# Mixture 0: VectorE alone reads PSUM for three of four chunks, and ScalarE makes the high half from SBUF

**Trace summary.** The page is one execution under the profiler, slowest core; times in us unless marked ns, Lnnn a source line. Parts: engine busy times, 40 slices in busy tenths (PEclk is TensorE's granted clock), DMA queues, the critical chain, the costliest instruction groups (busy, mean ns, idle before and its releaser), DMA issues.

```text
span 138.8 us, 3208 instructions; the slowest of 8 cores (136.6 to 138.8 us)
## 1 busy us (share of the span) xinstructions
PE 119.6 (86%) x1151; PEld 84.1 (61%) x1151; DVE 90.8 (65%) x274; ACT 68.7 (50%) x190; POOL 74.9 (54%) x107
## 2 busy tenths in 40 slices
PE   6089999999999689999995999999995989779930
PEld 1067644687556578878762768755771448669920
DVE  0035786774562895586867795567858868997673
ACT  3012424373443867978733838254682424557710
POOL 8201780309999878567699999000002331548633
PEclk9999999999999999999999999999999599999998
DMA  3999999999999998000000000000000000000001
GB/s 77 184 313 310 324 277 261 260 251 183 165 172 222 276 315 308 17 5 0 0 5 0 2 5 0 0 2 5 0 0 0 5 0 0 0 0 0 7 0 38
DMA packets 3343, 13.85 MB, mean 100 GB/s; under 512 B 504, under 2 KB 896, under 8 KB 2432
## 3 DMA queue, kind: packets, MB, share of 16 engines
q1 hardware_dynamic: 1744, 8.16, 18.6%
q0 software_dynamic: 1008, 3.67, 15.9%
q10 hardware_dynamic: 576, 1.81, 4.4%
HBM read 17.19 MB, written 0.13 MB: 125 GB/s over the span
## 4 chain that ended last, share of the span: by engine, by line
PE 62%; DVE 18%; DMA 5%; issue 5%; ACT 4%; POOL 3%; POOLq 1%; DVEq 0%; ACTq 0%
PE bank_a L369 10%; DMA head<-in_head 5%; PE bank_a L470 4%; PE bank_b L484 4%; PE bank_x L362 4%; PE bank_b L470 4%; PE bank_c L359 3%; PE bank_a L359 3%; PE bank_x L364 3%; PE bank_x L363 3%; PE bank_x L359 2%; PE bank_a L396 2%; POOL h L1154 2%; PE bank_x L369 2%; DVE ys L966 2%
## 5 line engine op out<-in xcount | busy, mean ns | idle before, releaser
L1139 POOL TENSOR_TENSOR wmix<-wmix 128x512 f16<-128x512 f32 x28 | 31.6, 1164 | 9.7 <-DMA wmix<-in_wmix 9.7
L1154 POOL TENSOR_TENSOR h<-h 128x256 f16<-128x256 f32 x40 | 26.8, 692 | 17.1 <-ACT h L771 10.1
L369 PE MATMUL bank_a<-idle 128*128 128x512 f16 x95 | 31.1, 415 | 1.2 <-DVE idle L1113 1.2
L362 PE MATMUL bank_x<-wmix,h 128*128 128x128 f16 x96 | 18.4, 219 | 3.3 <-POOL h L1154 1.9
L364 PE MATMUL bank_x<-wmix,h 128*128 128x128 f16 x96 | 18.4, 219 | 0.0
L363 PE MATMUL bank_x<-wmix,h 128*128 128x128 f16 x96 | 18.4, 219 | 0.0
L1148 POOL TENSOR_TENSOR rstd<-ve,half 128x1 f32<-128x1 f32 x8 | 4.6, 571 | 24.2 <-DVE ve L804 24.1
L369 PEld LDWEIGHTS bank_a<-idle 128*128 128x128 f16 x95 | 10.1, 113 | 8.0 <-issue 3.0
L362 PEld LDWEIGHTS bank_x<-wmix,h 128*128 128x128 f16 x96 | 9.3, 97 | 7.2 <-issue 4.3
L666 ACT ACTIVATE probs<-probs 128x512 f32<-128x512 f32 x12 | 7.2, 626 | 6.6 <-DVE probs L890 6.6
L747 ACT ACTIVATE h<-bank_b,head 128x256 f16<-128x256 f32 x16 | 7.6, 476 | 4.4 <-PE bank_b L364 3.9
(11 more groups left out here) (214 smaller groups left out, 290.7 us busy)
## 6 DMA issues: line engine op xcount, KB each, us to landing
wmix<-in_wmix SPq DMA_DIRECT2D x7, 1024.0 KB, 17.2
wmix<-in_wmix POOLq DMA_DIRECT2D x7, 512.0 KB, 23.6
watt<-in_watt ACTq DMA_DIRECT2D x1, 900.0 KB, 16.9
watt<-in_watt ACTq DMA_DIRECT2D x1, 584.0 KB, 11.2
head<-in_head SPq DMA_DIRECT2D x1, 287.5 KB, 6.7
watt<-in_watt ACTq DMA_DIRECT2D x1, 256.0 KB, 6.9
watt<-in_watt SPq DMA_DIRECT2D x1, 256.0 KB, 9.7
cs<-in_ctx SPq DMA_DIRECT2D x1, 128.0 KB, 6.7
```

The source lines that it names most:

```text
L362: mm(out, left(0), right(0), start=first, stop=False, skip_group_check=check)
L369: mm(banks[x][i][:], idle[:, 0:P], idle[:], start=True, stop=True)
L1139: g.tensor_tensor(wmix[:, 1, at], wmix32[:, at], wmix[:, 0, at], ALU.subtract).then_inc(*wmix_lo.done(n))
L1154: g.tensor_tensor(h16[:, n % HIDDEN, 1], h32[:, n % HIDDEN], h16[:, n % HIDDEN, 0], ALU.subtract).then_inc(*lo_by_pool.done(c))
```

**Timings so far.**

| what | value |
| --- | --- |
| time, median of 3 runs (lowest to highest) | 140.69 us (140.53 to 140.89) |
| the profiled execution's own time | 140.86 us |
| span of its slowest core, core 4 | 138.8 us (cores: 136.6 to 138.8) |
| mean granted TensorE clock, core 4 | 0.984 |
| busy over the span: TensorE, VectorE, ScalarE, GpSimd | 86%, 65%, 50%, 54% |
| busy from 50.0 to 52.5 us: TensorE, VectorE, ScalarE, GpSimd | 2.50, 1.92, 1.94, 1.68 us |
| busy from 60.0 to 62.5 us: the same | 2.20, 1.89, 1.89, 1.46 us |
| busy from 67.5 to 70.0 us: the same | 2.25, 1.83, 1.71, 1.97 us |
| `h` relu to high half, ScalarE, bank_a | first start 46.6 us, last 69.3 us |
| last `weigh` of mixture 0 in the chain that ended last | starts at 72.51 us |

**Computes.**

```python
gates = jax.nn.softmax(x @ Wg + bg, axis=-1)                      # 8 experts
hmid = jax.nn.relu(jnp.einsum('bsh,ehd->bsed', x, W1) + b1)       # 128 -> 512, each expert
eout = jnp.einsum('bsed,edh->bseh', hmid, W2) + b2                # 512 -> 128
y = jnp.einsum('bse,bseh->bsh', gates, eout)
return x + y
```

**Patch.** The fp32 relu output `h32` becomes the only thing read from PSUM in mixture 0. VectorE makes it for three of four chunks (all but n % 4 = 1, where ScalarE makes it). ScalarE makes the high half as a copy of `h32` from SBUF, one chunk behind. VectorE makes the low half of chunks 5, 13, 21 and 29 only, two chunks behind; GpSimd makes the other 28. A PSUM bank is free once `h32` has been made.

```diff
--- before.py
+++ after.py
@@ -256,8 +256,8 @@
 
         chunks = [(f, n) for f in range(2) for n in range(E * INNER[f])]
         experts = [(f, e) for f in range(2) for e in range(E)]
-        by_vector = [(0, n) for n in range(0, E * D0, 2)] + [(1, n) for n in range(E * F1)]
-        lo_by_vector = [(0, n) for n in range(3, E * D0, 4)]
+        by_vector = [(0, n) for n in range(E * D0) if n % 4 != 1] + [(1, n) for n in range(E * F1)]
+        lo_by_vector = [(0, n) for n in range(5, E * D0, 8)]
         up_full = Signal(sem("up_full"), chunks)
         silu_done = Signal(sem("silu_done"), [c for c in chunks if c[0]])
         h32_by_vector = Signal(sem("hidden_by_vector"), by_vector)
@@ -584,11 +584,7 @@
                     if n < total:
                         if n >= RING:
 
-                            if f:
-                                pe.wait_ge(*h32_by_vector.after((1, n - RING)))
-                            else:
-                                pe.wait_ge(*hi_done.after((0, n - RING)))
-                                pe.wait_ge(*h32_after((0, n - RING)))
+                            pe.wait_ge(*h32_after((f, n - RING)))
                         ups = (W_GA1, W_UP1) if f else (W_UP0,)
                         for k, first in enumerate(ups):
                             at = first + n * D
@@ -738,17 +734,19 @@
                 yield
 
             def mixture0():
-                for n in range(E * D0):
+                for n in range(E * D0 + 1):
                     c = (0, n)
-                    bias = cols[:, C_B1 + n:C_B1 + n + 1]
-                    act.wait_ge(*up_full.after(c))
-                    if n >= HIDDEN:
-                        act.wait_ge(*used_after((0, n - HIDDEN)))
-                    go(h16[:, n % HIDDEN, 0], up_bank(n)[:, 0:TOKENS], ACT.Relu, bias=bias).then_inc(*hi_done.done(c))
                     if c in h32_by_scalar.value:
+                        act.wait_ge(*up_full.after(c))
                         if n >= HIDDEN:
                             act.wait_ge(*lo_after((0, n - HIDDEN)))
-                        go(h32[:, n % HIDDEN], up_bank(n)[:, 0:TOKENS], ACT.Relu, bias=bias).then_inc(*h32_by_scalar.done(c))
+                        go(h32[:, n % HIDDEN], up_bank(n)[:, 0:TOKENS], ACT.Relu, bias=cols[:, C_B1 + n:C_B1 + n + 1]).then_inc(*h32_by_scalar.done(c))
+                    if n >= 1:
+                        c = (0, n - 1)
+                        act.wait_ge(*h32_after(c))
+                        if n - 1 >= HIDDEN:
+                            act.wait_ge(*used_after((0, n - 1 - HIDDEN)))
+                        go(h16[:, (n - 1) % HIDDEN, 0], h32[:, (n - 1) % HIDDEN], ACT.Copy).then_inc(*hi_done.done(c))
                     if n == BIASES:
                         lockstep(gate_biases)
 
@@ -974,14 +972,14 @@
                         lockstep(residuals)
                     if c in h32_by_vector.value:
                         bias = cols[:, C_B1 + n:C_B1 + n + 1]
-                        dve.wait_ge(*hi_done.after(c))
+                        dve.wait_ge(*up_full.after(c))
                         if n >= HIDDEN:
                             dve.wait_ge(*lo_after((0, n - HIDDEN)))
                         v.tensor_scalar(h32[:, n % HIDDEN], up_bank(n)[:, 0:TOKENS], bias, 0.0, ALU.add, ALU.max).then_inc(*h32_by_vector.done(c))
+                    c = (0, n - 2)
                     if c in lo_by_v.value:
                         dve.wait_ge(*hi_done.after(c))
-                        dve.wait_ge(*h32_after(c))
-                        tt(h16[:, n % HIDDEN, 1], h32[:, n % HIDDEN], h16[:, n % HIDDEN, 0], ALU.subtract).then_inc(*lo_by_v.done(c))
+                        tt(h16[:, (n - 2) % HIDDEN, 1], h32[:, (n - 2) % HIDDEN], h16[:, (n - 2) % HIDDEN, 0], ALU.subtract).then_inc(*lo_by_v.done(c))
                     if n >= LAG and (n - LAG) % inner == inner - 1:
                         weigh(0, (n - LAG) // inner)
                         if (n - LAG) // inner == BIASED - 1:
@@ -1150,7 +1148,6 @@
             def lo(f, n):
                 c = (f, n)
                 pool.wait_ge(*hi_done.after(c))
-                pool.wait_ge(*h32_after(c))
                 g.tensor_tensor(h16[:, n % HIDDEN, 1], h32[:, n % HIDDEN], h16[:, n % HIDDEN, 0], ALU.subtract).then_inc(*lo_by_pool.done(c))
 
             def load_hi(n):
```

**Effect.** Change in run time: +0.61%.

The kernel became slower. It took 141.84 us (median of 20 runs) where the kernel before took 141.01 us in the same comparison; the ratio is 1.0061, 95% interval 1.0034 to 1.0087. These medians hold runs in which the cores of one die were slow, and the ratio does not; without such runs the medians are 141.59 and 140.89 us. In the profiled execution of after core 6 began the first up product of mixture 0 at 49.92 us, where the others began at 43.1 to 46.2, and took 142.3 us; what held it up lies ahead of the mixture, and no cause of it is shown. So lines of after are read on core 4 (138.6 us, granted clock 0.995), the core shown of before.

What follows compares the result with a forecast made beforehand. The prediction took TensorE to bound mixture 0, held up by a late start and a chain in VectorE's order. It set 1.8 us won against 0.9 us lost, net 0.9 us won, for 139.8 us, range 138.7 to 141.3.

Steps and rivals of the forecast that it cites:

- TensorE bounds the stage at 0.66 us for a chunk: Mixture 0, where TensorE never waits: one chunk takes 0.66 us, 21 us for 32 chunks.
- VectorE's wait and low half for the last chunk of an expert were on the path: Mixture 0, chunk 4k+3: taking both out of VectorE's order wins 0.3 to 0.4 us in five or six experts, 1.8 us.
- The 5 us by which the stage seemed longer than 32 times 0.66 us: Mixture 0: about 26 us against 21 us for 32 chunks, put down to the late start and the VectorE-GpSimd chain.
- VectorE, with 2.4 us of work for four chunks against TensorE's 2.6, fits: Mixture 0 after the change: 3 x 0.48 + 0.60 + half of 0.66 = 2.4 us for four chunks, within TensorE's 2.6.
- GpSimd fits narrowly, and that its lack of slack is the strongest way to a slower kernel: Mixture 0: GpSimd's 2.5 of 2.6 us carry the start's delay through, 141.6 us; slower by over 0.3% had chance 0.22.
- the start costs 0.5 us, since the high half of chunk 0 comes behind a late fp32 value: Start of mixture 0: chunk 0's h32 begins at 48.20, its high half then adds 0.41 us and a handover, 0.5 us.
- chunk 3's fp32 value, now VectorE's, is late behind the residuals: Start of mixture 0: h32 of chunk 3 falls to VectorE, behind the residuals; a loss with no size of its own.
- the tail costs 0.2 us more because GpSimd makes the low half of chunk 31: End of mixture 0: h32, high half, low half of chunk 31 take 0.2 us more, as GpSimd makes the low half.

**Why the prediction was wrong.**

**The cause.** The kernel is 0.6% slower because the four low halves of mixture 0 that VectorE keeps come late: each stands two chunks and one fp32 value behind, in a VectorE that now also has three of four fp32 values, and takes 0.90 us beside GpSimd. And because the high half now comes behind the fp32 value, 0.5 us are lost at the start. With nothing but those four low halves given to GpSimd the changed kernel takes 0.9956 (0.9903 to 1.0008) of the time of before and not 1.0061, and the steady part of the mixture, from the first down product's start to the last one's, falls from 22.74 to 21.50 us, where it was 22.43 before.

The stage, from the first up product to the last expert sum on one core, adds up in steps. Before it is 27.15 us. Taking all eight low halves off VectorE makes it 25.84 us (-1.3). Changing who reads PSUM and making the high half from SBUF makes it 26.78 us (+0.9). Putting four low halves back on VectorE, two chunks behind, makes it 27.95 us (+1.2). Of the 0.9, 0.5 us are the start and 0.44 the steady part (21.06 to 21.50 us), for which no run parts the serial order from who reads PSUM. The change took half of the eight low halves off VectorE and gave back more than all eight were worth.

**That TensorE bounds the stage at 0.66 us for a chunk: right.** Chunks follow each other at 0.66 us wherever no pause falls in, in all kernels.

**That VectorE's wait and low half for the last chunk of an expert were on the path, and their going wins 0.3 to 0.4 us in each of five or six experts, 1.8 us: the mechanism was right, the size too large.** The kernel before without VectorE's low halves won 1.3 us of the stage (27.15 to 25.84), and 0.9951 (0.9910 to 0.9992) of the time of before is its whole gain. In the kernel before TensorE's pauses lay at few experts: 0.46 and 0.48 us before the down products of chunks 16 and 24, and 0.11 to 0.13 before those of 12, 14, 18 and 26. The 5 us by which the stage seemed longer than 32 times 0.66 us are 6.0 by the traces (27.15 - 21.1): 1.9 us is idle time at the start, 1 us TensorE's own work on the gate biases (pauses of 0.22 and 0.73 us, on core 4 of every kernel), 1.4 us those six pauses, and the rest the end of the stage.

**That VectorE, with 2.4 us of work for four chunks against TensorE's 2.6, fits: this is the step that failed.** It used a mean of 0.66 us for a low half and an average over two experts, and no deadline for the low half. The 0.66 us was a mean of two things. The low halves on VectorE in the kernel before and in the kernel after (ns, least, median, most):

```profile
L984 DVE TENSOR_TENSOR h<-h x8: 426/756/891, 50.2 to 71.0; 128x256 f16<-128x256 f32 x8
```

```profile
L982 DVE TENSOR_TENSOR h<-h x4: 897/897/899, 51.9 to 70.4; 128x256 f16<-128x256 f32 x4
```

One takes 0.43 us when GpSimd is idle, and in the new order it always begins 0.05 us behind the start of one of GpSimd's and takes 0.90. In the expert that has one, VectorE's work is 3 x 0.48 + 0.90 + 0.60 = 2.9 us, above 2.6. And its place leaves no room for that: a chunk's low half is wanted 4 x 0.66 = 2.64 us after its up product, and it begins only behind the fp32 value made two chunks on, at 2 x 0.66 + 0.48 = 1.8 us, so that it ends at 2.8 and TensorE goes on after a handover of 0.15 us. TensorE paused 0.33 us before the down products of chunks 13 and 21, 0.77 us before that of 29 (0.30 with no low half on VectorE), and 0.72 us (0.22) before that of 16, whose fp32 value waited behind the low half, the expert sum and the biases. With the 0.66 us that were reckoned with, the pause before 13 would have been some 0.1 us (an estimate: 58.28 + 0.66 + 0.15 = 59.09 us, where TensorE was free at 59.0). Made one chunk sooner, the same four low halves took 0.73 us (the first) and 0.69 to 0.70, the pauses before 13, 21 and 29 were gone, and the steady part was 21.89 us. So of the 1.24 us that the low halves cost, 0.85 went with the late place and the 0.90 us together, which no run parts, and 0.39 is the load that they are to VectorE anywhere.

**That GpSimd fits narrowly, and that its lack of slack is the strongest way to a slower kernel: wrong.** Given all 32 low halves, GpSimd still waited 1.7 us in them and the stage was the shorter by 1.2 us. The outcome was on the side that this rival named, 141.8 us against its 141.6, but that is luck: its cause was a GpSimd with nothing left to catch up with, so that the start's delay makes every down product late, and the pauses stood before the down products of four chunks instead.

**That the start costs 0.5 us, since the high half of chunk 0 comes behind a late fp32 value: right.** From first up to first down product is 2.79 or 3.56 us in most cores before and 3.29 or some 4.1 after, and with the high halves of chunks 0 to 3 made from PSUM again it is 2.78 or 3.57 us in five cores; in the other three it stays at 4.1 to 4.2, where GpSimd, which also splits the weights into halves, ends that work late.

**That chunk 3's fp32 value, now VectorE's, is late behind the residuals: right, but hidden.** It shows only when the start is put right: then chunk 3's down product came 0.7 us late in the cores with the shortest start, since two residual additions took 1.46 us beside GpSimd. In the changed kernel itself they ran while GpSimd still waited for the later high half, and took 0.48 us in six of eight cores.

**That the tail costs 0.2 us more because GpSimd makes the low half of chunk 31: the size fits by luck.** The pauses before the last four down products are 0.99 us together and were 0.81, but 0.77 of them is the wait for VectorE's low half of chunk 29; before chunk 31 there is none.

**The sum.** Forecast was 1.8 won against 0.9 lost, 139.8 us; of the 0.9 the start and the tail were priced, 0.7 together, and 0.2 had no term of its own. The traces show 0.5 us lost at the start and 0.3 us lost in the steady part, where 1.8 us were to be won: 1.4 won by taking the old low halves off VectorE, 0.4 lost by the rest of the change and 1.2 by the four low halves that stayed. Some 0.3 us came back after the stage, through the granted clock.

**What to carry to other kernels.**

Don't add up an engine's work over a period and call it fitting: set each piece against the deadline of what waits for it, in the engine's program order, and use its duration with its neighbour busy, if the neighbour will be busy. Before moving work between three engines, move the one suspected piece alone: here one line in the old kernel (all low halves to GpSimd) took 0.5% off, and the large change around it cost 0.9 us of stage. Taking readers away from PSUM gained nothing here, where the low halves were what TensorE waited for, and the serial order that replaced them cost 0.5 us at the start of the pipeline.

**What the runs showed of the hardware.**

**VectorE and GpSimd get in each other's way when both work from SBUF.** Two low halves begin almost together in the kernel after (core 4):

```profile
58.23 1.48 POOL L1151 TENSOR_TENSOR h<-h 128x256 f16<-128x256 f32 x2
58.28 0.90 DVE L982 TENSOR_TENSOR h<-h 128x256 f16<-128x256 f32 x1
```

and in the kernel before VectorE's begins as one of GpSimd's ends:

```profile
58.43 1.50 POOL L1154 TENSOR_TENSOR h<-h 128x256 f16<-128x256 f32 x2
58.97 0.43 DVE L984 TENSOR_TENSOR h<-h 128x256 f16<-128x256 f32 x1 [0.55 <-ACT h L751]
```

The same subtraction takes 0.90 us in the one and 0.43 in the other; GpSimd's next one is stretched too, from 0.67 to over 0.8 us (1.48 and 1.50 us for two). VectorE's fp32 values, read from PSUM, took 0.47 to 0.49 us in both kernels. The Trainium skill, page "SBUF — State Buffer", section "Who interferes with whom", says that a VectorE instruction with two SBUF inputs contends with a GpSimd one that reads SBUF, and that whichever comes second waits for the whole of the first. By that rule VectorE, beginning 0.05 us into a GpSimd low half of 0.67 us, would wait 0.62 us and take 0.62 + 0.43 = 1.05 us, an estimate. The trace has 0.90 us: the direction agrees, and the size is 0.15 us below. In the kernel before the first of GpSimd's two ends 0.13 us after VectorE's begins, and VectorE's took 0.43 us, as beside an idle GpSimd: there the trace shows no wait.

A small operation shows the wait more plainly. VectorE's scaling of the gates, 128x8, in the kernel before, on core 4 beside GpSimd's weight splits (it makes the low halves of the weights) and on core 1 behind the last of them:

```profile
45.91 2.26 POOL L1139 TENSOR_TENSOR wmix<-wmix 128x512 f16<-128x512 f32 x2
47.19 1.02 DVE L935 TENSOR_SCALAR gates<-ge,sm 128x8 f32<-128x8 f32 x1
```

```profile
45.73 1.15 POOL L1139 TENSOR_TENSOR wmix<-wmix 128x512 f16<-128x512 f32 x1
47.00 0.23 DVE L935 TENSOR_SCALAR gates<-ge,sm 128x8 f32<-128x8 f32 x1
```

It takes 0.23 us alone, and beside a split it ends 0.04 us after the split does (48.21 and 48.17 us). The fp32 value of chunk 0 stands right behind it, and these 0.8 us are the difference between starts of 2.8 and 3.6 us.

**The stretches at 1.2 GHz fall at other places in other versions.** In the kernel before without VectorE's low halves two of eight cores had one just behind the stage. Core 0 (TensorE, weight loads, VectorE, ScalarE, GpSimd; granted clock):

```profile
72.00:73.50 1.50, 1.23 (x8) 0.83 (x8) 0.53 (x2) 0.69 (x4) 1.50 (x2) 1.00 0.00 0
73.50:75.00 1.50, 1.50 (x14) 1.22 (x13) 0.86 (x2) 1.40 (x4) 1.50 (x2) 0.61 0.00 0
75.00:76.50 1.50, 1.50 (x12) 0.80 (x10) 0.71 (x3) 1.36 (x4) 1.50 (x3) 0.50 0.00 0
76.50:78.00 1.50, 1.50 (x11) 0.94 (x12) 0.90 (x3) 0.07 (x1) 1.50 (x2) 0.75 0.00 0
```

TensorE had been idle for 1.79 us, to 72.27 us, between the mixture and the next layer's first transpose. From the last expert sum to the end this core took 67.0 us and the others without such a stretch 65.6 us, so 1.4 us of a core's gain can go that way. In the changed kernel without VectorE's low halves, and in the one that makes the high halves of chunks 0 to 3 from PSUM besides, such a stretch also fell into the start of the mixture in two cores each, within 0.8 us of the end of TensorE's wait for the first low half, and the stages of these cores took 28.5 to 30.5 us. How often that falls on the slowest core was not measured; it may be why the stage's gain of 1.3 us shows as 0.5% of the time and not as 0.9%.
